# Five row-summed tiles, more thirds, a longer tail, and stores issued by ScalarE

**Trace summary.** One profiled execution on the slowest core, in us unless ns is written; L12 is line 12 of the kernel. 1 busy time (PEld: TensorE's weight loads), 2 busy tenths in 40 slices (PEclk: granted clock), 3 DMA queues, 4 the chain that ended last, 5 costly groups with the idle time before them and its releaser, 6 DMA issues.

```text
span 2577.0 us, 57264 instructions
## 1 busy us (share of the span) xinstructions
PE 1933.6 (75%) x20056; PEld 1360.1 (53%) x20056; DVE 2444.1 (95%) x1747; ACT 2092.2 (81%) x2538; POOL 2259.0 (88%) x1287
## 2 busy tenths in 40 slices
PE   6788788878877767777777677777677777777774
PEld 5788778878877434344444444444344444434441
DVE  7899999999998999999999999999999999999997
ACT  6788888888887688888888888888888888888774
POOL 8899999999997598988889889888898998988887
PEclk9889889889887787778677787777878767777775
DMA  9999999999990099999999999999999999999985
GB/s 336 409 399 363 355 329 357 353 340 348 354 355 18 18 323 329 320 318 325 321 325 323 320 323 320 319 318 320 317 324 328 327 323 324 323 313 330 310 308 217
DMA packets 254637, 810.74 MB, mean 315 GB/s; under 512 B 48378, under 2 KB 59940, under 8 KB 254500
## 3 DMA queue, kind: packets, MB, share of 16 engines
q1 hardware_dynamic: 251096, 802.33, 88.9%
q10 hardware_dynamic: 3404, 6.30, 0.6%
HBM read 532.19 MB, written 276.34 MB: 314 GB/s over the span
## 4 chain that ended last, share of the span: by engine, by line
issue 33%; POOL 28%; DMA 19%; ACT 8%; DVE 4%; PE 3%; SPq 2%; ACTq 1%; POOLq 1%; DVEq 0%
POOL image L545 21%; DMA out<-image 16%; ACT normed L590 6%; POOL gates_sb L539 4%; DMA image<-in_x 3%; PE csum_ps L936 1%; DVE wmax L854 1%; SPq L378 1%; DVE cmax_b L864 1%; DVE scaled L881 1%; ACTq L590 1%; POOL scaled L493 1%; POOL gate_ws L528 1%; POOL z_h L513 1%; POOL ws_parts L525 1%
## 5 line engine op out<-in xcount | busy, mean ns | idle before, releaser
L545 POOL TENSOR_TENSOR image<-image,scaled 128x1024 f32<-128x1024 f32 x424 | 999.7, 2366 | 180.0 <-DVE scaled L881 179.2
L633 ACT ACTIVATE normed<-image,small 128x1024 f32<-128x1024 f32 x512 | 631.6, 1235 | 150.8 <-DMA image<-in_x 107.1
L689 ACT ACTIVATE scaled<-image,small 128x1024 f32<-128x1024 f32 x502 | 620.4, 1236 | 125.0 <-POOL image L545 122.3
L590 ACT ACTIVATE normed<-image,small 128x1024 f32<-128x1024 f32 x512 | 589.3, 1151 | 75.7 <-issue 15.5
L854 DVE TENSOR_REDUCE wmax<-normed 128x16 f32<-128x2048 f32 x256 | 581.1, 2270 | 21.2 <-ACT normed L633 20.4
L864 DVE TRANSPOSE_TENSOR_REDUCE cmax_b<-normed 128x64 f32<-128x2048 f32 x256 | 588.9, 2301 | 0.0
L780 DVE SCALAR_TENSOR_TENSOR gates_ps<-image,small,gates_ps 128x1024 f32<-128x1024 f32 x480 | 587.1, 1280 | 0.0
L1003 PE MATMUL csum_ps<-normed,mean_strip 128*32 128x128 f32 x8192 | 419.0, 339 | 196.9 <-ACT normed L633 180.3
L881 DVE TENSOR_TENSOR scaled<-gates_ps,scaled 128x1024 f32<-128x1024 f32 x427 | 512.5, 1201 | 33.4 <-PE gates_ps L1127 17.4
L915 PE MATMUL conv_ps<-ident,image 128*128 128x128 f32 x4096 | 488.1, 282 | 26.0 <-ACT normed L606 14.7
L915 PEld LDWEIGHTS conv_ps<-ident,image 128*128 128x128 f32 x4096 | 474.9, 147 | 33.0 <-issue 27.5
(11 more groups left out here) (113 smaller groups left out, 1664.5 us busy)
## 6 DMA issues: line engine op xcount, KB each, us to landing
image<-in_x SPq DMA_DIRECT2D x256, 1024.0 KB, 7.5
out<-image SPq DMA_DIRECT2D x512, 512.0 KB, 5.2
image<-in_x SPq DMA_DIRECT2D x480, 512.0 KB, 5.0
kept_pools<-normed ACTq DMA_DIRECT2D x16, 384.0 KB, 3.8
z_h<-kept_pools SPq DMA_DIRECT2D x32, 128.0 KB, 3.7
pix<-via_s SPq DMA_DIRECT2D x240, 12.0 KB
bands<-via_lines SPq DMA_DIRECT2D x1, 2688.0 KB, 11.8
z_w<-kept_pools SPq DMA_DIRECT2D x16, 128.0 KB, 4.8
```

Of the source, the lines that this page charges most:

```text
L545: pool.tensor_tensor(image[:, r, f, :], image[:, r, f, :], product, ALU.add).then_inc(added, 1)
L590: act.activation(square_junk, image[:, k, f, :], ACT.Square, bias=col(SHIFT, f), accum_out=squares[:, n, k, f:f + 1]).then_inc(squared, 1)
L633: act.activation(normed[:, k % 2, f, :], image[:, k, f, :], ACT.Identity, scale=col(A, f), bias=col(D, f)).then_inc(normed_ready, 1)
L689: act.activation(scaled_unit(s, last), image[:, r, f, :], ACT.Identity, scale=col(A3, f), bias=col(D3, f)).then_inc(scaled_ready, 1)
```

**Timings so far.**

| what | before |
|---|---|
| time, median of 3 (us) | 2582.8 |
| profiled execution, its own time (us) | 2578.75 |
| its span (us) | 2577.0 |
| VectorE busy, share of the span | 95% |
| GpSimd busy | 88% |
| ScalarE busy | 81% |
| TensorE busy | 75% |
| stretch 1110 to 1260 us (phase 2): VectorE, GpSimd, ScalarE busy (us of 150) | 145.48, 132.02, 122.82 |
| the same stretch: DMA share, GB/s | 0.95, 321 |
| phase 1, 300 to 500 us: VectorE waits for TensorE's turns (L792, 3 times, us) | 5.5 |
| phase 1, 300 to 500 us: VectorE waits for GpSimd's folds (L792, 5 times, us) | 3.7 |
| phase 2, 1500 to 1715 us: VectorE waits for ScalarE's normalised tiles (L854, 6 times, us) | 3.3 |

**Reference program.**

```python
# x: (16, 256, 128, 128) float32; statistics over images, rows and columns
x_norm = (x - mean) * rsqrt(var + EPS) * bn_w + bn_b
def _zpool(z): return stack([z.max(axis=1), z.mean(axis=1)], axis=1)
def _gate(z, w, b): return sigmoid(_conv7(_zpool(z), w, b))   # 7 x 7 taps
o1 = transpose(_gate(x1, wH, bH) * x1, (0, 2, 1, 3))   # x1: channels and rows swapped
o2 = transpose(_gate(x2, wW, bW) * x2, (0, 3, 2, 1))   # x2: channels and columns swapped
o3 = _gate(x_norm, wS, bS) * x_norm
return x + gamma * (o1 + o2 + o3) / 3.0
```

**Change tried.** The column sums of five tiles come from TensorE instead of four, in three copies instead of two, and those of eleven are folded. Six of the folded tiles get a third fold on GpSimd before VectorE's reduction instead of three. At an image's end the turns of the column sums go ahead of those of the maxima and signal `w_turned`, for which VectorE waits in place of `pools_turned`. The taps of one convolution are spread over five steps instead of six. The last image's tail begins at step 8 instead of 12, has six buffers instead of four, and VectorE does every fourth addition from step 9 instead of every third from step 12. In phase 2, outside the last image, ScalarE issues the stores of the units in `ACT_STORES`, each right behind the wait of the scaling two steps later; SyncE keeps the other seven and the loads. The fetches of the spatial gates move behind the load of a step.

```diff
--- before.py
+++ after.py
@@ -55,9 +55,11 @@
     BANDS = 3 * 2 * TAPS
     FLIPS = -(-BANDS // 4)
     IDENTS = 11
-    GROUP = (1, 5, 9, 13)
+    GROUP = (1, 4, 7, 10, 13)
     FOLDED = [k for k in range(TILES) if k not in GROUP]
-    GROUPED = UNITS // len(GROUP)
+    GROUPED = (8, 6, 6, 6, 6)
+    COPIES = {GROUP[1] + 1: (0, 1), GROUP[3] + 1: (2, 3), GROUP[4] + 2: (4,)}
+    assert sum(GROUPED) == UNITS
     WIDE = TPX // P
     SLICES = P // ROWS
     MASK_AT = (TILES - 1) * ROWS
@@ -84,16 +86,17 @@
     S_ROWS.update({step: 0 if part == UP else GROUPS // 2 for step, part in FIRST_S.items()})
     assert all(s >= 4 * g - 4 for s, g in S_ROWS.items() if g)
     POOLS_BACK, POOLS = min(S_MAX) + 1, range(11, 14)
-    H_CONV = {14 + n: range(2 * TAPS * n // 6, 2 * TAPS * (n + 1) // 6) for n in range(6)}
+    H_CONV = {15 + n: range(2 * TAPS * n // 5, 2 * TAPS * (n + 1) // 5) for n in range(5)}
     H_SIGMOID = max(H_CONV) + 1
     FILL = UNITS - LEAD
     ON_POOL = (1, 5, 15, 19, 23)
     assert max(STACK_NEW) < UNITS and min(POOLS) > min(S_MAX) and min(EARLY) > max(SIGMOID) - UNITS
 
 
-    TAIL = 12
-    DVE_ADDS = range(TAIL, 2 * TILES, 3)
-    assert TAIL % 4 == 0 and TAIL > UNITS - LEAD
+    ACT_STORES = [s for s in range(UNITS - 2) if s not in ON_POOL]
+    TAIL, TAIL_SLOTS = 8, 6
+    DVE_ADDS = range(TAIL + 1, 2 * TILES, 4)
+    assert TAIL % 2 == 0 and TAIL > UNITS - LEAD + 1
 
     with ExitStack() as ctx:
         def sb(name, shape, dt=F32):
@@ -136,7 +139,7 @@
         folded = scaled[:, :, :].rearrange("p b (f r w) -> p b f r w", f=HALVES, w=W // 2)
         fold2 = cmax_b[:, :, :, :, :].rearrange("p f b r c -> p f (b r c)")
         folded2 = fold2.rearrange("p b (f r w) -> p b f r w", f=HALVES, w=W // 4)
-        grouped = normed[:, 0, 1, :].rearrange("p (t c) -> p t c", c=C)
+        grouped = [normed[:, 0, 1, t * C:(t + 1) * C] for t in range(4)] + [gates_sb[:, C:2 * C]]
         h_total = normed[:, 1, 1, TPX - C:TPX]
         square_junk = normed[:, 0, 0, :]
         hmax = normed[:, 1, 0, 0:HALVES * W].rearrange("p (f w) -> p f w", w=W)
@@ -188,6 +191,7 @@
         w_grouped = sem("w_grouped")
         grouped_out = sem("grouped_out")
         masked = sem("masked")
+        w_turned = sem("w_turned")
         h_added = sem("h_added")
         fold_used = sem("fold_used")
         h_summed = sem("h_summed")
@@ -251,8 +255,9 @@
 
         def scaled_unit(s, last):
 
-            if last and s >= TAIL and s % 4 >= 2:
-                return normed[:, 0, s % 2, :]
+            slot = (s - TAIL) % TAIL_SLOTS
+            if last and s >= TAIL and slot < 4:
+                return normed[:, slot // 2, slot % 2, :]
             return scaled[:, s % 2, :]
 
         def dve_adds(s):
@@ -285,10 +290,10 @@
 
         def third(i):
 
-            return i % 4 == 3
+            return i % 2 == 0
 
         def thirds(n, i):
-            return n * (len(FOLDED) // 4) + i // 4
+            return n * ((len(FOLDED) + 1) // 2) + (i + 1) // 2
 
 
         OUT_ROWS = {UP: slice(0, H // 2), LOW: slice(H // 2, H)}
@@ -334,10 +339,12 @@
             sp.wait_ge(consts, IDENTS)
             pools_back(N - 1)
 
-            def leave_gate_s(m, part):
+            def leave_gate_s(m, part, first=False):
 
                 sp.wait_ge(ws_split, (half_count(m, part) + 1) * SPLIT)
                 for b in range(2):
+                    if part == UP and b == 1 and not first:
+                        sp.wait_ge(gates_ready, unit(m - 1, TILES - GTILES, 0))
                     sp.dma_start(via_s[OUT_ROWS[part], :, b * W // 2:(b + 1) * W // 2],
                                   ws_parts[b * H // 2:(b + 1) * H // 2, :, C // 2:]).then_inc(s_left, 16)
 
@@ -360,16 +367,17 @@
                     if s == POOLS_BACK and not last:
                         sp.wait_ge(ws_conv, half_count(j, LOW) + 1)
                         pools_back(after)
-                    if s in S_ROWS and not (last and S_ROWS[s] == 0):
-                        spread_gate_s(j + 1 if S_ROWS[s] == 0 else j, S_ROWS[s])
+                    if s in S_ROWS and S_ROWS[s] == 0 and not last:
+                        spread_gate_s(j + 1, 0)
                     if goes(LEAVE_S, s, False, last):
                         leave_gate_s(gate_image(j, LEAVE_S[s]), LEAVE_S[s])
                     r, f = divmod(s, HALVES)
                     late = dve_adds(s + 1) if last else 0
-                    sp.wait_ge(added, unit(j, r, f) + 1 - late)
-                    if late:
-                        sp.wait_ge(dve_added, late)
-                    sp.dma_start(out_t[here, r][:, f], image[:, r, f]).then_inc(stored[s], 16)
+                    if last or s not in ACT_STORES:
+                        sp.wait_ge(added, unit(j, r, f) + 1 - late)
+                        if late:
+                            sp.wait_ge(dve_added, late)
+                        sp.dma_start(out_t[here, r][:, f], image[:, r, f]).then_inc(stored[s], 16)
 
                     b = (s - 1) % UNITS
                     r, f = divmod(b, HALVES)
@@ -379,7 +387,9 @@
                     if s < 1 and not first:
                         sp.wait_ge(stored[b], 16 * j)
                         sp.dma_start(image[:, r, f], x_t[here, r][:, f]).then_inc(reloaded[b], 16)
-            leave_gate_s(0, UP)
+                    if s in S_ROWS and S_ROWS[s] != 0:
+                        spread_gate_s(j, S_ROWS[s])
+            leave_gate_s(0, UP, True)
             spread_gate_s(0, 0)
             step(0, N - 1, 0, first=True)
             with sp.Fori(1, N - 1) as j:
@@ -484,11 +494,11 @@
                         make_lines()
                     if first and i == 4:
                         pickers()
-                    if not first and i == 2:
+                    if not first and i == 4:
                         add_h(n - 1)
                     pool.wait_ge(loaded[k], 16 * (n + 1))
                     if not (first and i < 2):
-                        pool.wait_ge(fold_used, folds(n, i) - 1)
+                        pool.wait_ge(fold_used, folds(n, i) - (i > 0))
                     px = image[:, k].rearrange("p f (r w) -> p f r w", w=W)
                     pool.tensor_tensor(folded[:, b], px[:, :, :, 0:W // 2], px[:, :, :, W // 2:W],
                                        ALU.add).then_inc(fold_ready, 2 * HALVES if k - 1 in GROUP else HALVES)
@@ -589,11 +599,12 @@
                             act.wait_ge(squared, tile(n, k) * HALVES + f)
                         act.activation(square_junk, image[:, k, f, :], ACT.Square, bias=col(SHIFT, f),
                                        accum_out=squares[:, n, k, f:f + 1]).then_inc(squared, 1)
-                    if k in (GROUP[1] + 2, GROUP[3] + 2):
-                        half = int(k > GROUP[2])
-                        act.wait_ge(w_grouped, GROUPED * (n * len(GROUP) + 2 * half + 2))
-                        act.activation(grouped[:, 2 * half:2 * half + 2].rearrange("p t c -> p (t c)"),
-                                       turn_ps[:, half, :], ACT.Identity).then_inc(grouped_out, 1)
+                    if k in COPIES:
+                        first_t, last_t = COPIES[k][0], COPIES[k][-1]
+                        act.wait_ge(w_grouped, n * UNITS + sum(GROUPED[:last_t + 1]))
+                        to = grouped[4] if first_t == 4 else normed[:, 0, 1, first_t * C:(last_t + 1) * C]
+                        act.activation(to, turn_ps[:, first_t // 2 % 2, 0:len(COPIES[k]) * C], ACT.Identity
+                                       ).then_inc(grouped_out, 1)
                 act.wait_ge(h_maxed, n + 1)
                 for f in range(HALVES):
                     last = act.activation(hmax[:, f], hmax_raw[:, f], ACT.Identity, scale=col(SIGN, f))
@@ -670,11 +681,11 @@
                 act.activation(stack[OLD:KBOTH, :, g + 1:g + 1 + old], picked_ps[OLD:KBOTH, :, 0:old], ACT.Identity
                                ).then_inc(w_stacked, 1)
 
-            def scale(j, r, f, first=False, last=False):
+            def scale(j, here, r, f, first=False, last=False):
 
                 s = 2 * r + f
-                before = s - 4 if last and s >= TAIL + 4 else s - 2
-                if last and s in (TAIL + 2, TAIL + 3):
+                before = s - TAIL_SLOTS if last and s >= TAIL + 4 else s - 2
+                if last and TAIL <= s < TAIL + 4:
 
                     act.wait_ge(c_maxed, tile(N, 0))
                     act.wait_ge(w_maxed, tile(N, 0))
@@ -686,6 +697,9 @@
                     act.wait_ge(pool_gated, pool_units(i, b) + 1)
                 elif not first or before >= 0:
                     act.wait_ge(added, unit(j, 0, before) + 1 - (dve_adds(before) if last else 0))
+                if not last and before in ACT_STORES:
+                    r0, f0 = divmod(before, HALVES)
+                    act.dma_start(out_t[here, r0][:, f0], image[:, r0, f0]).then_inc(stored[before], 16)
                 act.activation(scaled_unit(s, last), image[:, r, f, :], ACT.Identity,
```

(36 more changed lines are left out.)

**Forecast.** The prediction took ScalarE to bound phase 1 and VectorE phase 2. From 2583 us it took 12 for phase 1 and 4 for the tail, nothing for phase 2: about 2567 us, range 2530 to 2604 us.

**Effect.** The edit cost 1.1% of the run time.

The changed kernel takes 2609.78 us (median of 4, 2605.64 to 2615.59), against 2582.56 us before in the same comparison: 1.0109 of before, 95% interval 1.0081 to 1.0137. It is slower by 1.1%. The profiled execution took 2605.64 us, its span 2603.9 us.

What follows compares the result with a forecast made beforehand.

Steps and rivals of the forecast that it cites:

- I expect these to cancel and put down nothing: Phase 2, moved stores: SyncE's freed waits against stores queued behind ScalarE's normalising, taken to cancel, 0 us.
- Phase 2 is held by VectorE.: Phase 2: VectorE was taken as the bound, busy 145.48 of 150 us, with DMA at 0.95 beside it.
- some 4 us: Phase 2: all of VectorE's idle time was said to give some 4 us an image; not counted in the sum.
- They cost ScalarE 25 issues of 0.34 us, it still fits.: Phase 2, ScalarE: issuing the moved stores costs 8.5 us an image, fitting within some 15 us of waits.
- The rival: Phase 2: four steps gain 0.8 us if landings lengthen by 1 us; about 2600 us; slower by over 0.2%: 0.30.
- Phase 1: 12 us less.: Phase 1, bound by ScalarE: 0.5 to 1 us less for each of 16 images, 8 to 16 us, 12 in the sum.
- The extra copy: Phase 1, ScalarE: one more copy of column sums, costing 0.6 us earlier in each image.
- ScalarE's wait for the turns at an image's end: Phase 1: a wait of 2.44 us, to shrink as masked matmuls behind the last copy halve, about 1.04 us.
- The tail: 4 us less.: Last image's tail: six buffers loosen the circle of VectorE, ScalarE and GpSimd; GpSimd's additions set its end; 4 us less.

**Why the prediction was wrong.**

The forecast was 2567 us, 16 us faster; the kernel became 27 us slower. **The main cause is the place of the fetches of the spatial gates**, which the diff moves behind a step's load and so behind the landing of a store. With the fetches put back ahead of the load and the stores left on ScalarE (one of them given back to SyncE, to free the fetch behind it), the kernel took 2564.2 us, against 2608.3 us for the changed kernel beside it. With all stores back on SyncE and the fetches still late it took 2600.6 us, and 2558.7 us with both put back. The late fetch costs 42 to 44 us with either engine issuing the stores. Against it stand 25 us gained in phase 1 and 3 us in the last image. Some 9 to 11 us of loss are left in phase 2 when no fetch is late: an image took 107.14 us (all stores on SyncE) and 107.31 us (24 on ScalarE) instead of 106.57 us. No run separates there the taps over five steps from the rest.

- *"I expect these to cancel and put down nothing" for phase 2.* This is the step that failed. The sum for phase 2 looked at ScalarE's issues and at the stores' and loads' landings and left out the last hunk of SyncE's program, two moved lines. An image went from 106.57 to 109.93 us. The hunk bears on transfers of only 12 KB, but TensorE's matmul of the next group waits for it: its wait for that fetch rose from 33.2 to 214.0 us over the kernel. The time from the last addition that guards the buffer to the fetch's issue grew by 1.3 to 2.5 us (medians for three of the groups), and VectorE, the bound of phase 2, stood idle 45.6 us instead of 21.7 us in the 800 us from 1300 to 2100 us.
- *"Phase 2 is held by VectorE."* Right, and the delay that reached it was paid in full: 24 us more idle time in 7.3 images are 3.3 us an image, and an image became 3.36 us longer. Its whole idle time was 3 us an image before (4.52 of 150 us in the stretch before), not some 4 us as the forecast put it.
- *"They cost ScalarE 25 issues of 0.34 us, it still fits."* Right in kind. An issue took 0.338 us. ScalarE's waits for loads fell from 55.2 to 5.6 us between 1300 and 2100 us and its waits for GpSimd rose from 44.8 to 114.3 us. With all fetches early the latter are still 110.3 us in a kernel that is 44 us faster, so they are nearly all slack. What the issues cost is open: 3 to 15 us in all with the fetches early.
- *The rival: a circle of store, load and normalising through ScalarE, with later landings, about 2600 us.* That its time was near is luck, as its mechanism was not there. Landings did not lengthen (stores 5.2 us before, 5.0 us for ScalarE's after; loads 5.0 and 4.9 us), and a loaded unit lies ready longer before it is normalised, 2.06 instead of 0.46 us (means over the steps of medians over images).
- *Phase 1: 12 us less.* Right in mechanism, but put at half of its size. From the first to the last issue of an image's pooled sums the period fell from 49.92 to 48.47 us, and the first scaling of phase 2 began 24.9 us earlier. Two terms were mis-sized. The extra copy was put at its own 0.6 us, but it fits in part into the gap between two squares, beside the read of the accumulator: in the kernel before, squares follow each other at 1.37 us and at 1.63 us across a copy, so it costs 0.26 us. The timeline of ScalarE there:

```profile
494.96 1.16 ACT L590 ACTIVATE normed<-image,small 128x1024 f32<-128x1024 f32 x1
496.03 0.18 ACT L590 ACTIVATION_READ_ACCUMULATOR normed<-image,small  x1
496.33 1.15 ACT L590 ACTIVATE normed<-image,small 128x1024 f32<-128x1024 f32 x1
497.39 0.18 ACT L590 ACTIVATION_READ_ACCUMULATOR normed<-image,small  x1
497.48 0.57 ACT L595 ACTIVATE normed<-turn_ps 128x512 f32<-128x512 f32 x1
497.96 1.14 ACT L590 ACTIVATE normed<-image,small 128x1024 f32<-128x1024 f32 x1
```

And ScalarE's wait for the turns at an image's end fell by 1.35 us, from 37.7 to 16.1 us over the 16 images, where 1.04 us was expected of it. The timeline of the changed kernel at one such end:

```profile
458.86 0.36 ACT L606 ACTIVATE gates_sb<-turn_ps 128x256 f32<-128x256 f32 x1
...
459.27 0.70 PE L950 MATMUL csum_ps<-gates_sb 128*128 128x256 f32 x2 [3.75 <-ACT gates_sb L606]
...
460.45 0.38 ACT L616 ACTIVATE normed<-conv_ps 128x256 f32<-128x256 f32 x1 [0.64 <-PE csum_ps L929]
...
461.48 0.34 ACTq L620 DMA_DIRECT2D kept_pools<-normed  x1
```

The two masked matmuls take 0.70 us there, not the 1.04 us that halving the old 2.08 us gives, because TensorE idles less ahead of them and mostly still has its full clock. At nine of 15 image ends, behind 3.7 to 3.9 us of idle time, the pair took 0.70 us and ScalarE waited some 0.65 us; at the other six, behind 4.7 to 6.1 us, the pair took 1.22 us and ScalarE waited 1.58 us. The windows of TensorE at three image ends, before and then after (us, busy, granted clock, DMA share, GB/s):

```profile
470.90:473.80 2.90, 2.90 (x8) 0.50 1.01 350
520.30:523.20 2.90, 2.90 (x8) 0.50 0.98 376
569.60:572.60 3.00, 2.92 (x8) 0.50 1.02 396
```

```profile
459.00:460.40 1.40, 1.13 (x6) 1.00 1.02 386
507.60:508.90 1.30, 0.39 (x4) 0.83 0.97 384
556.00:557.40 1.40, 0.51 (x3) 0.50 1.08 386
```

Before, the granted clock at these ends was 0.50, the 1.2 GHz level, after idle times of 6.9 to 7.7 us. After, it was 1.00, the 2.4 GHz level, behind 3.75 us of idle time, 0.83 at the second, where it fell within the stretch, and 0.50 at the third, behind 5.22 us. The Trainium skill, "TensorE: Matmul & The Clock Gate", section "What's actually happening", says that the throttled state is the default and activity releases it. The trace agrees: the clock was 0.50 behind each of the long idle times of before, and 1.00 where TensorE had been busy until 3.75 us earlier.
- *The tail: 4 us less.* About right: with stores and fetches put back the last image took 86.1 us instead of 89.4 us, though no run has the tail alone. In the changed kernel it took 90.9 us, since its fetches are late too.

**What to carry to other kernels.**

A small transfer is priced by what it stands behind, not by its bytes: when waits are taken out of a queue's program, go through every transfer whose safety they guarded, and find for it the earliest event that frees its buffer. Here the buffer holds rows of the spatial gate, and that event was the matmul that last read them, not the landing of a store; the semaphore was already there. When one consumer's wait is closed and the time hardly falls, look whether the same late producer now holds the bound engine directly. With the taps one step earlier, ScalarE's 23.2 us of waiting for them was gone between 1300 and 2100 us, but VectorE's wait for the gates rose from 7.9 to 21.2 us.

**What the runs showed of the hardware.**

Giving the stores a second issuing engine moved bytes no faster: DMA carried 320 GB/s or so in phase 2 with all stores on SyncE and with 24 of 32 on ScalarE, the fetches early in both (slices of the page of 312 to 330 GB/s and 309 to 327 GB/s between the filling and the last image). The Trainium skill, "DMA: Bandwidth & Descriptors", section "Issuing engines are not separate DMA queues", says that such transfers share the same 16 engines and only the issue time is saved. The runs agree, with about 320 GB/s either way.

A fetch of 12 KB, issued while stores and loads of 512 KB are in flight, was followed by its matmul no sooner than 3.2 us after the issue of the pair's second transfer, in any image of the changed kernel's trace from 2 to 13. That is the shortest lead seen there, not a bound; the medians of the eight groups lie between 3.7 and 6.1 us.
